# Embedding tower on one core: which tables are picked by one-hot matmuls, how the first window is ordered, and the layout of the regrouping scratch

### Which function is being tuned?

```python
# ids [2048, 26], tables tbl_0..tbl_25 [rows, 128] f32, bottom [2048, 128] f32
e = jnp.stack([tbl_f[ids[:, f]] for f in range(26)], axis=1)        # one row of each table
all_emb = jnp.concatenate([bottom[:, None, :], e], axis=1)          # [2048, 27, 128]
gram = jnp.einsum('bfd,bgd->bfg', all_emb, all_emb)
z = gram[:, TRIU_I, TRIU_J]                                         # 351 pairs, k=1
h = jnp.concatenate([z, bottom], axis=1)                            # [2048, 479]
h = jnp.maximum(h @ W_top1 + b_top1, 0.0)                           # 512
h = jnp.maximum(h @ W_top2 + b_top2, 0.0)                           # 256
y = h @ W_top3
```

### What does the change do?

The four 1000-row tables are picked for all tiles, and four 1250-row tables take their place as those that tiles 0 and 1 gather; tiles 14 and 15 gather only two of these. The ids are loaded in two parts. The first two low halves are computed from the high half in SBUF instead of from a copy of it in PSUM; the high and low halves of three later tables are made at the end of the first window. Part of the staging of tile 0 comes ahead of the last pick of its window, and its turns lie one step apart. The raw rows go to other buffers. For all chunks but the last, the scratch is laid out strip by strip, and read with twelve DMAs instead of three. Both kernels compute the same.

```diff
 
 
 HP = 125
-HOT = [9, 2, 21, 4, 22, 7, 8, 24, 12, 13]
-ODD_A, ODD_B = [2, 4, 8, 12], [2, 6, 10]
+HOT = [2, 4, 7, 8, 9, 21, 22, 24, 12, 13]
+ODD_A, ODD_B = [2, 6, 10], [2, 4, 8, 12]
 EVEN_A, EVEN_B = [0, 3, 7, 11, 14], [0, 2, 5, 9, 13]
 STARTS = [ODD_A, ODD_A, ODD_B, ODD_B, EVEN_A, EVEN_A, EVEN_A, [0, 2, 6, 10, 14], EVEN_B, EVEN_B]
 NHOT = len(HOT)
...
 RING = 4
 
 
-EXTRA = {0: 1, 1: 1, 14: 1, 15: 1}
-GATHERS = [(t, g) for t in range(NT) for g in range(NGROUP + EXTRA.get(t, 0))]
+EXTRA = {0: 4, 1: 4, 14: 2, 15: 2}
+GATHERS = [(t, g) for t in range(NT) for g in range(NGROUP + (t in EXTRA))]
+WIDTH = [GROUP if g < NGROUP else EXTRA[t] for t, g in GATHERS]
 ROWS_RING = 10
-
-
-LOADED = [8, 9, 7, 4, 5, 6, 0, 1, 2, 3]
-RAW_AT = ["E0", "E1", "E2", "W2", "GR", "HT", "W2", "W1", "H1", "W1"]
+EARLY = 8
+SHOWN = 2
+AHEAD = [6, 7, 8]
+
+
+LOADED = [8, 9, 7, 4, 5, 6, 2, 3, 0, 1]
+RAW_AT = ["E0", "E1", "E2", "HD", "GR", "HT", "WA", "WB", "HD", "WA"]
 
 
 def blocks():
 
     out = []
     for n in range(NHOT):
-        picked = [t for t in range(NT) if GROUP * EXTRA.get(t, 0) <= n]
+        picked = [t for t in range(NT) if EXTRA.get(t, 0) <= n]
         for s, e in zip(STARTS[n], STARTS[n][1:] + [NT]):
             tiles = sorted([t for t in picked if s <= t < e], key=lambda t: t % RING)
             out.append((n, s, tiles))
...
         botT = sb("botT", [P, 2, CN])
         gram = sb("gram", [P, NF, 2 * G])
         zT = sb("zT", [P, 3, CN])
-        h1T = sb("h1T", [P, H1 // P, CN])
-        h2T = sb("h2T", [P, H2 // P, CN])
+        hidden = sb("hidden", [P, (H1 + H2) // P, CN])
+        h1T, h2T = hidden[:, 0:H1 // P, :], hidden[:, H1 // P:, :]
         ysb = sb("ysb", [P, 2, 2 * G])
-        w1_sb = sb("w1_sb", [P, 4, H1])
-        w2_sb = sb("w2_sb", [P, H1 // P, H2])
+        weights = sb("weights", [P, 4 * H1 + H1 // P * H2])
+        w1_sb = weights[:, 0:4 * H1].rearrange("p (c n) -> p c n", n=H1)
+        w2_sb = weights[:, 4 * H1:].rearrange("p (c n) -> p c n", n=H2)
         w3_sb = sb("w3_sb", [P, H2 // P])
         b1_sb = sb("b1_sb", [P, H1 // P])
         b2_sb = sb("b2_sb", [P, H2 // P])
...
 
         emb_flat = embT[0:HP, :, :].rearrange("p b f -> p (b f)")
         RAW = {"E0": emb_flat[:, 0:1280], "E1": emb_flat[:, 1280:2560], "E2": emb_flat[:, 2560:3840],
-               "W1": w1_sb[0:HP, :, :].rearrange("p c n -> p (c n)"),
-               "W2": w2_sb[0:HP, :, :].rearrange("p c n -> p (c n)"),
-               "H1": h1T[0:HP, :, :].rearrange("p c n -> p (c n)"),
+               "WA": weights[0:HP, 0:1280], "WB": weights[0:HP, 1280:2560],
+               "HD": hidden[0:HP, :, :].rearrange("p c n -> p (c n)"),
                "GR": gram[0:HP, :, :].rearrange("p j g -> p (j g)"),
                "HT": hotT[0:HP, 0:GROUP, :].rearrange("p n b -> p (n b)")}
         raw = [RAW[RAW_AT[k]][:, 0:CUT[n] * P] for k, n in enumerate(LOADED)]
-        hot_int = zT[0:NPICK, 0:2, :].rearrange("p c n -> p (c n)").bitcast(I32)
+        hot_int = zT[:, 0:2, :].rearrange("p c n -> p (c n)").bitcast(I32)
 
         featP = psum("featP", [P, 3, 512])
         idsP = psum("idsP", [P, 2, 512])
         workP = psum("workP", [P, 3, 512])
 
-        ids_in = sem("ids_in")
-        hot_ids_in = sem("hot_ids_in")
+        ids_in = [sem(f"ids_in_{b}") for b in range(2)]
+        hot_ids_in = [sem(f"hot_ids_in_{b}") for b in range(2)]
         table_in = [sem(f"table_in_{s}") for s in sorted(set(RAW_AT))]
         bottom_in = [sem(f"bottom_in_{b}") for b in range(2)]
         weights_in = sem("weights_in")
...
             return steps
 
         def turns(t):
-            return [("turn", t, g) for g in range(NGROUP + EXTRA.get(t, 0))]
+            return [("turn", t, g) for g in range(NGROUP + (t in EXTRA))]
 
         def picks_from(t):
             return [("pick", p, 0) for p in range(NPICK) if PICKS[p][1] == t]
...
         def first_window():
 
             picks, rows = picks_from(0), turns(0)
-            steps = []
-            for k, x in enumerate(picks):
-                steps += [x] + (rows[k // 2:k // 2 + 1] if k % 2 == 1 else [])
             first, second = picks_from(2)[:2]
-            return steps + rows[len(picks) // 2:] + [("gram", 0, 0), first, ("gram", 0, 1), second]
+            steps = picks[:1]
+            for k in range(len(rows) - 1):
+                steps += [picks[k + 1], rows[k]]
+            return steps + rows[-1:] + picks[NFIRST - 1:] + [("gram", 0, 0), first, ("gram", 0, 1), second]
 
         def last_windows():
 
...
         def write_products(eng, c, strips):
 
             n = G * len(CHUNKS[c])
-            lines = scratch[c % 2, 0:(NF + 1) * NF * Q * n].rearrange("(i j q g) -> q i j g", j=NF, q=Q, g=n)
+            pattern = "(i j q g) -> q i j g" if c == LAST else "(q i j g) -> q i j g"
+            lines = scratch[c % 2, 0:(NF + 1) * NF * Q * n].rearrange(pattern, j=NF, q=Q, g=n)
             for q in strips:
                 eng.dma_start(lines[q], gram[32 * q:32 * q + NF + 1, :, 0:n]).then_inc(gram_out, 16)
 
...
 
             n = G * len(CHUNKS[c])
             eng.wait_ge(gram_out, 16 * Q * (c + 1))
+            if c < LAST:
+                for kt in parts:
+                    for q in range(Q):
+                        at = (q * NF * (NF + 1) + kt * KI * (NF + 1) + 1) * n
+                        src = scratch[c % 2, at:at + KI * (NF + 1) * n].rearrange("(i s x) -> i s x", i=KI, x=n)
+                        eng.dma_start(zT[0:K, kt, q * n:(q + 1) * n], src[:, 0:SHIFTS, :]).then_inc(z_in[c % 2], 16)
+                return
             for kt in parts:
                 at = (kt * KI * (NF + 1) + 1) * Q * n
                 src = scratch[c % 2, at:at + KI * (NF + 1) * Q * n].rearrange("(i s x) -> i s x", i=KI, x=Q * n)
...
                 if RAW_AT[k] in RAW_AT[:k]:
                     sp.wait_ge(lo_ready, max(i for i in range(k) if RAW_AT[i] == RAW_AT[k]) + 1)
                 load_table(k)
+                if k == 1:
+                    sp.dma_start(idx_all[:, EARLY:, :], ids[:, EARLY:, :]).then_inc(ids_in[1], 16)
+                    sp.dma_start(hot_int[64:64 + NPICK - NFIRST, :], hot_ids[NFIRST:, :]).then_inc(hot_ids_in[1], 16)
                 if k == 4:
                     load_bottom(0)
             load_bottom(1)
             sp.wait_ge(lo_ready, NHOT)
-            sp.dma_start(w1_sb[:], w1.rearrange("(c p) n -> p c n", p=P)).then_inc(weights_in, 16)
-            sp.dma_start(w2_sb[:], w2.rearrange("(c p) n -> p c n", p=P)).then_inc(weights_in, 16)
+            sp.dma_start(w1_sb, w1.rearrange("(c p) n -> p c n", p=P)).then_inc(weights_in, 16)
+            sp.dma_start(w2_sb, w2.rearrange("(c p) n -> p c n", p=P)).then_inc(weights_in, 16)
             for dst, src in ((w3_sb, w3), (b1_sb, b1), (b2_sb, b2)):
                 sp.dma_start(dst[:], src).then_inc(weights_in, 16)
 
...
             for c in rowid:
                 nc.gpsimd.iota(rowid[c][:], [[1, c]], base=0, channel_multiplier=c,
                                allow_small_or_imprecise_dtypes=True).then_inc(rowid_ready, 1)
-            pool.wait_ge(ids_in, 16)
+            pool.wait_ge(ids_in[0], 16)
             for k, (t, g) in enumerate(GATHERS):
                 slot = k % ROWS_RING
+                if k == EARLY:
+                    pool.wait_ge(ids_in[1], 16)
                 if k >= ROWS_RING:
                     before = GATHERS[k - ROWS_RING]
                     pool.wait_ge(feat_full, FEAT[("turn", before[0], before[1])] + 1)
-                for m in range(GROUP):
+                for m in range(WIDTH[k]):
                     nc.gpsimd.indirect_dma_start(
                         rows[:, slot, m, :], None, tables[(COLD + HOT)[GROUP * g + m]],
                         bass.IndirectOffsetOnAxis(ap=idx_all[:, k, m:m + 1], axis=0),
...
             def make_lo(k):
 
                 n = LOADED[k]
-                if k < len(FIRST):
-                    dve.wait_ge(hi_shown, k + 1)
+                if SHOWN <= k < NFIRST:
+                    dve.wait_ge(hi_shown, k + 1 - SHOWN)
                     hi = workP[0:HP, :, :].rearrange("p b n -> p (b n)")[:, 0:CUT[n] * P]
                 else:
                     dve.wait_ge(hi_ready, k + 1)
                     hi = hot_hi[n][:].bitcast(F32).rearrange("p c d -> p (c d)")
                 nc.vector.tensor_tensor(hot_lo[n][:].rearrange("p c d -> p (c d)"), raw[k], hi,
                                         ALU.subtract).then_inc(lo_ready, 1)
+                if k == 1:
+                    dve.wait_ge(hot_ids_in[1], 16)
+                    later = slice(64, 64 + NPICK - NFIRST)
+                    nc.vector.tensor_copy(hot_idf[later, :], hot_int[later, :]).then_inc(consts_ready, 1)
                 if k == 2:
                     dve.wait_ge(lo_ready, 3)
                     nc.vector.memset(embT[:, :, NF:FP], 0.0).then_inc(consts_ready, 1)
...
             make_lo(0)
             for step in STEPS:
                 kind, x, y = step
```

(87 more changed lines are left out.)

### Where does the old version spend its time?

How to read it: one execution, slowest core, us unless ns; L and a number is a source line. 1 busy time by engine, 2 the same in 40 slices (tenths; PEclk the granted TensorE clock), 3 DMA queues, 4 the chain that set the end, 5 groups by cost and what they waited for, 6 DMA issues and landing times.

```text
span 381.3 us, 12761 instructions
## 1 busy us (share of the span) xinstructions
PE 347.9 (91%) x5800; PEld 299.2 (78%) x5800; DVE 226.5 (59%) x183; ACT 132.4 (35%) x235; POOL 260.8 (68%) x280
## 2 busy tenths in 40 slices
PE   0777799899999999999999999999999989988985
PEld 0766687678788878878888878879888968977875
DVE  4799389999475665769666384657436613610221
ACT  2761453333251515124152424205252515244100
POOL 6777778777777777777777777777777777771000
PEclk9999899999999999999999999999999989999999
DMA  7984224466222631226312352226322632254130
GB/s 190 246 222 119 55 51 108 120 175 152 71 58 65 133 102 51 69 54 135 97 51 71 86 144 59 67 53 130 101 58 71 133 97 55 67 128 105 36 60 1
DMA packets 44602, 36.69 MB, mean 96 GB/s; under 512 B 33325, under 2 KB 38391, under 8 KB 44549
## 3 DMA queue, kind: packets, MB, share of 16 engines
q1 hardware_dynamic: 34169, 17.79, 19.9%
q0 software_dynamic: 8704, 17.84, 18.0%
q10 hardware_dynamic: 1675, 0.26, 0.4%
HBM read 29.67 MB, written 6.20 MB: 94 GB/s over the span
## 4 chain that ended last, share of the span: by engine, by line
PE 79%; DVE 8%; DMA 5%; issue 3%; ACT 2%; SPq 1%; DVEq 0%; ACTq 0%
PE featP L591 17%; PE featP L592 16%; PE workP L624 14%; PE workP L645 11%; PE workP L660 8%; PE featP L607 7%; DVE onehot L435 5%; PE workP L641 4%; DVE hot_lo L450 3%; PE idsP L564 2%; DMA embT<-table 2%; DMA scratch<-gram 1%; DMA w_sb<-table 1%; DMA zT<-scratch 1%; PE workP L673 1%
## 5 line engine op out<-in xcount | busy, mean ns | idle before, releaser
L364 POOL DMA_INDIRECT rows<-table,idx_all x272 | 259.9, 956 | 84.1 <-issue 81.0
L435 DVE TENSOR_TENSOR onehot<-idsP,rowid 125x1536 fp32r<-125x1536 f32 (+4 forms) x115 | 188.2, 1688 | 28.4 <-PE featP L592 27.4
L591 PE MATMUL featP<-onehot,hot_hi 125*128 125x512 f32 (+2 forms) x406 | 145.5, 367 | 14.6 <-DVE hot_lo L450 7.3
L592 PE MATMUL featP<-onehot,hot_lo 125*128 125x512 f32 (+2 forms) x406 | 141.1, 356 | 0.0
L591 PEld LDWEIGHTS featP<-onehot,hot_hi 125*128 125x128 f32 x406 | 78.6, 194 | 25.3 <-DVE hot_lo L450 7.6
L592 PEld LDWEIGHTS featP<-onehot,hot_lo 125*128 125x128 f32 x406 | 78.8, 194 | 7.4
L624 PEld LDWEIGHTS workP<-embT 128*32 128x32 f32 x4096 | 46.9, 109 | 24.3 <-issue 21.5
L624 PE MATMUL workP<-embT 128*32 128x27 f32 x4096 | 57.0, 195 | 8.8 <-issue 2.9
L497 ACT COPY hotT<-featP 128x512 f32<-128x512 f32 (+3 forms) x49 | 22.7, 473 | 95.1 <-PE featP L592 95.1
L645 PE MATMUL workP<-zT,w_sb 126*128 126x256 f32 (+1 forms) x216 | 49.1, 364 | 0.5 <-DMA zT<-scratch 0.4
L521 ACT COPY embT<-hotT 128x512 f32<-128x512 f32 (+1 forms) x44 | 35.7, 876 | 34.5 <-PE workP L624 27.4
(11 more groups left out here) (32 smaller groups left out, 96.1 us busy)
## 6 DMA issues: line engine op xcount, KB each, us to landing
scratch<-gram SPq DMA_DIRECT2D x28, 189.0 KB
rows<-table,idx_all POOLq DMA_INDIRECT x272
zT<-scratch SPq DMA_DIRECT2D x21, 126.0 KB
embT<-table SPq DMA_DIRECT2D x2, 560.0 KB
w_sb<-table SPq DMA_DIRECT2D x2, 560.0 KB
botT<-bottom SPq DMA_DIRECT2D x8, 128.0 KB, 2.4
w_sb<-w SPq DMA_DIRECT2D x1, 1024.0 KB
w_sb<-table SPq DMA_DIRECT2D x2, 448.0 KB
```

What stands on the lines that cost most here:

```text
L364: nc.gpsimd.indirect_dma_start(rows[:, slot, m, :], None, tables[(COLD + HOT)[GROUP * g + m]], bass.IndirectOffsetOnAxis(ap=idx_all[:, k, ...
L435: nc.vector.tensor_tensor(onehot[:, j % 3, 0:hi - lo, 0:cols], idsP[0:HP, p % 2, 0:cols].unsqueeze(1).to_broadcast([HP, hi - lo, cols]), r ...
L591: nc.tensor.matmul(acc, hot_hi[n][:, c, :], columns, start=c == 0, stop=False)
L592: last = nc.tensor.matmul(acc, hot_lo[n][:, c, :], columns, start=False, stop=c == CUT[n] - 1)
```

### What were the times without the change?

| what | before |
|---|---|
| time, median of 3 runs | 382.7 us (380.99 to 384.01) |
| profiled execution, its own time | 383.29 us |
| its span | 381.3 us |
| TensorE matmul busy | 347.9 us (91%) |
| VectorE busy | 226.5 us (59%) |
| ScalarE busy | 132.4 us (35%) |
| GpSimd busy | 260.8 us (68%) |
| chain that ended last | PE 79%, DVE 8%, DMA 5%, issue 3%, ACT 2% |

### What happened to the run time?

Run time went up by 9.2%.

| | before | after |
|---|---|---|
| time, median of 4 runs | 383.28 us (380.99 to 384.01) | 419.59 us (414.73 to 421.31) |
| ratio, 95% interval | | 1.092 (1.080 to 1.103) |
| profiled execution, its span | 381.3 us | 416.8 us |
| TensorE matmul busy | 347.9 us | 369.8 us |
| mean granted clock of TensorE | 0.991 | 0.955 |

The change makes the kernel 36 us slower. The ratio is taken from the fast runs alone, without the 421.31 us, which fell in a slower state of the chip. Part 1, part 4 and one group of part 5 of the page after answer to the earlier trace rows; SPq is the queue of SyncE, on which the scratch transfers are issued.

What follows compares the result with a forecast made beforehand. The prediction took TensorE to bound the kernel from about 50 us on, waiting before that. Gains of 10.1 us against costs of 2.4 us gave about -7.7 us, hence 375 us, with a range of 369 to 380 us.

Steps and rivals of the forecast that it cites:

- twelve reads for three: In the tail, twelve strip reads in place of three were estimated to add perhaps 0.5 us.
- The sum: Whole kernel: gains of 10.1 us against costs of 2.4 us, about 7.7 us faster.
- the strongest way to a slower kernel: First layer: late serial strip reads stall eight chunks about 1 us each, VectorE delays TensorE; 386 us; over 1% slower 0.07.
- The first low half without the PSUM copy, behind smaller id loads: Before the first picks: dropping the first table's PSUM copy saves 1.2 us, smaller id loads about as much again.
- One shorter compare and less staging: First window: one VectorE compare of 1.7 us saved; some 2.3 us of staging done before the last pick.
- its clock did not fall: First gram, 40 to 50 us: removing the hole was to recover 1.7 us of TensorE clock.
- TensorE's hole between 60 and 80 us: Of 2.4 us lost there, about 1.5 us saved as three low halves move into VectorE's idle time.
- All terms of the first 80 us together: Table copy, id loads, compare, low halves, staging, clock and the 60 to 80 us stretch: 10.1 us gained.
- Picks grow by 2.3 us, and four transposes fewer give back 0.4: TensorE's picks grow from 1328 to 1352 tile-chunks, costing 2.3 us, less 0.4 us for four fewer transposes.
- The step that the gathers stay ahead: GpSimd's gathers end about 5 us sooner, so they were to stay ahead.

### Why was the prediction wrong?

**The main cause is the number of reads issued on one queue.** Twelve strip reads for a chunk in place of three cost 32 us: with the scratch put back and all else of the change kept, the kernel took 387.9 us for 419.6, and the strips alone took the kernel before from 382.6 to 418.5 us. Each strip read holds SyncE's queue about 0.73 us, nearly as long as one of the three old reads with four times the bytes (0.76 us), so the twelve hold it 9.3 us a chunk for 2.3, and the last is issued 5.4 us later after the writes. Cutting the three reads into twelve without the strips lost 48 us, so the number of reads is enough to lose the time, without the 256-byte pieces. No run spread the reads over two queues. The reads stand one behind the other, 0.04 us apart. This agrees with the Trainium skill ("Perfetto Trace Analysis", DMA Instruction — HWDGE (DVE, Sync)), by which the issuing sequencer is free for its next instruction only once all descriptors of a DMA are generated.

**The failed step: that twelve reads for three "may add 0.5 us" in the tail, an estimate.** The sum put the other chunks at nothing. The mechanism was named on the other side, as the strongest way to a slower kernel, but at about 1 us for each of eight chunks. It was mis-sized twice: in place of 0.5 us, or 8 us, the runs showed 32 to 36 us. The seven extra microseconds of issue were not read from the queue's rows, though the kernel before showed three reads in 2.34 us. And there was little room for them. In one chunk of the kernel before TensorE already waited 0.45 us for the pairs, and went on 3.1 us after the issue of the three reads had ended (310.6 for 307.5 us). In the second chunk the reads were issued by 136.6 us, so that by the same 3.1 us the pairs were there at 139.7; TensorE came at 140.0, with 0.3 us to spare, an estimate. After the change the waits for the pairs came to 11.9 us (longest 3.9). After them TensorE ran at half clock: the mean clock fell from 0.991 to 0.955, which is about 15 us, an estimate from the two means and spans, and in the profiled run with the scratch put back it was 0.991 again. TensorE's waits for which the profile shows no releaser grew by 9.0 us, but 4.4 of these came with the scratch put back too, and belong to the last step below.

**The first low half without the PSUM copy, behind smaller id loads: right, and given back at once.** The first pick's matmul began at 9.95 us for 12.03, 2.1 us sooner and near the 2.4 us forecast. But the second part of the ids was put between the second and third table. The third table's high half began at 16.9 us where it was 13.4, its low half at 19.0 where it was 17.6. That the id loads cause this is read from their place in the queue; no run tried it.

**One shorter compare and less staging: right in kind for the staging; the compare was not measured alone.** Staging on the chain fell by about 2 us, the first gram began at 40.2 us for 42.8, its clock did not fall, and TensorE's hole between 60 and 80 us closed from 2.4 to 0.6 us. All terms of the first 80 us together gave about 5 us (the first products are written from 78.5 us for 83.4), where 10.1 were forecast.

**Picks grow by 2.3 us, and four transposes fewer give back 0.4: somewhat more was lost, and late.** With the scratch put back the lead on the kernel before was 5.5 us at the first products, still 4.1 us at tile 9's (256.0 for 260.0 us), gone at tile 11's (298.3 for 297.5), in the windows where two blocks of four tiles stand in place of two tiles each, and 2.35 us at tile 13's. With six idle matmuls put in at the start as well, it was 4.8, 4.1, 0.3 and 1.3 us. So 3.2 to 3.5 us of lead went where 1.9 were forecast, in single traces that differ by a microsecond or so among themselves. Of the forecast 7.7 us of gain some 1.3 to 2.4 us were left in front of the tail (the last two tiles), even without the strips.

**A step that the prediction did not have: position in TensorE's list.** Without the strips the change was 5.3 us slower than before, and six useless matmuls at the start took it to 384.0 us, no different from before; 58 of them in the kernel before took that from 382.5 to 388.1. In the dense products of the last tiles TensorE waits at places 254 to 256 instructions apart for nothing that the profile shows, and the change moved those places: the six are twelve matmuls in the trace, and moved a wait by just twelve matmuls. That these are waits for instructions is read from this distance and from the moving; the profile names no releaser. The loss with the 58 is only just clear of noise (1.001 to 1.022). The distance agrees with the Trainium skill ("Runtime: NRT & Kernel Launch", Instruction fetch mechanics): blocks of 256 instructions, fetched ahead. By that page crossing a boundary is mostly hidden; here the waits are up to 2.8 us, and the measurement decides. Why a block would come late is open: with the scratch put back no instruction packet arrived from 334 to 341 us, just ahead of the first of these waits, while 2931 packets of other queue traffic took 58% of the DMA engines, but no run took that traffic away.

The step that the gathers stay ahead held: no transpose waited for gathered rows, and the gathers waited 23.5 us for transposes, for 0.9 before.

### What carries over to other kernels?

A layout that makes transfers larger on one side and more numerous on the other is to be priced by the issuing queue: DMAs times the issue time in the queue's rows, on top of the landing, against the time at which the consumer comes, and not by bytes or packets alone. When a bound engine waits a few microseconds, look up its clock behind the wait too. And in a kernel with unrolled, dense runs of tiny instructions, as here, a change of under 2% can be its position in the instruction list: pad the list and measure again before the change is judged.

### What did the runs show of the hardware?

- The issue of one of these reads on SyncE's queue is nearly a fixed price: 605 ns for 28 to 42 rows of 1 KB, 733 ns for 126 rows of 256 bytes, 757 ns for 126 rows of 1 KB.
- A write of a strip took the queue 489 ns (median) when each row's products lie together in the scratch, and 870 ns when they are split into pieces of 256 bytes.
- Six matmuls of the first layer took 2.93 us right after a wait, at a granted clock of 0.50, and 1.30 us later, at 1.00.
- Waits of 1.4 to 2.8 us in TensorE's list, without a releaser in the profile and at places 254 to 256 instructions apart, move with the position of the list: six matmuls that do nothing moved one by twelve matmuls, and made a kernel of 388 us 3.9 us faster.
- While twelve 1 KB-piece reads for a chunk were issued, and just after, TensorE's products stopped 25 times for 0.15 to 0.43 us, 8.5 us in all, in steps of about 0.65 us, those of the reads. No run shows the cause.
